# Two PSUM banks for the first score pass and three for the second, with the sequence gate inside layer 1's loop and the rank product two steps later

### Which function is being tuned?

```python
def _combine_weights(logits):
    vals, idx = jax.lax.top_k(logits, K)
    w = jax.nn.softmax(vals, axis=-1)
    onehot = (idx[..., None] == jnp.arange(E)).astype(w.dtype)
    return jnp.sum(w[..., None] * onehot, axis=-2)

def _seq_moe(h, gw, gb, w1, b1, w2, b2):
    cw = _combine_weights(h.mean(axis=1) @ gw + gb)
    ...
for l in range(L):
    x = x + _attn(_ln(x, ln1_w[l], ln1_b[l]), wq[l], wk[l], wv[l], wo[l], ...)
    h = _ln(x, ln2_w[l], ln2_b[l])
    moe = _token_moe if l % 2 == 0 else _seq_moe
    x = x + moe(h, gate_w[l], gate_b[l], e_w1[l], e_b1[l], e_w2[l], e_b2[l])
```

### What was edited?

The first pass gets two banks and the second three. In layer 0 the rank product goes from step 9 to step 11 of a body, the gate's steps behind it and part of the scatters with it. In layer 1 each of the first seven batches is normalised (GpSimd), transposed (TensorE) and scaled and summed (ScalarE) in the body two after its own; six of the results are written to DRAM and read back when the attention's stacks are free. The gate is computed for seven sequences in the last body and for the eighth behind the first experts.

```diff
         def first_banks(ph):
-            return 3
+            return 2
 ...
+            def spill_hidden(b):
+                sp.wait_ge(tok["hT_ready"], Q0 + b + 1)
+                sp.dma_start(hT_dram[b], w1_sb[:, 4 + b % 2, :]).then_inc(seq["hT_spilled"], 16)
+
+            def load_hidden(batches_):
+                sp.wait_ge(layer[1].s["scores_k"], (2 * NB - 1) * UNITS)
+                for b in range(*batches_):
+                    sp.wait_ge(seq["hT_spilled"], (NB - 2) * 16)
+                    sp.dma_start(hT_all[:, b * S:(b + 1) * S], hT_dram[b]).then_inc(seq["hT_loaded"], 16)
 ...
-            sp.wait_ge(seq["picked"], 1)
+            sp.wait_ge(tok["finished"], NB)
+            sp.wait_ge(layer[1].s["av_done"], (2 * NB - 1) * STEPS)
             def fill_slots(j):
+                sp.wait_ge(seq["picked"], 2 if isinstance(j, int) and j else 1)
 ...
-            SCATTER_STEPS = (12, 13, 14, 15)
-            SCATTER_STEPS_NEXT = (0, 2, 10, 11)
+            SCATTER_STEPS = (13, 14, 15)
+            SCATTER_STEPS_NEXT = (0, 2, 10, 11, 12)
 ...  (GpSimd, in the bodies)
+                            if ph is layer[1] and i >= NB + 2 and k < 2:
+                                route_normalise(i - 2, k)
+                            if ph is layer[1] and i == 2 * NB and k == 9:
+                                sequence_gap(0)
-                            if routed_at(ph, i, 1) and k == 15:
+                            if ph is not outer and i >= ph.first_batch + 1 and k == 15:
                                 route_rstd(i - 1)
 ...  (ScalarE)
+            def sequence_affine(b):
+                act.wait_ge(tok["xT_ready"], Q0 + b + 1)
+                if b >= NB - 2:
+                    act.wait_ge(layer[1].s["scores_k"], (2 * NB - 1) * UNITS)
+                dst = w1_sb[:, 4 + b % 2, :] if b < NB - 2 else hT_all[:, b * S:(b + 1) * S]
+                act.activation(dst, MA[:, :], ACT.Identity, bias=cols[:, LN2B + 1:LN2B + 2],
+                               scale=cols[:, LN2W + 1:LN2W + 2], accum_out=hsum[:, b:b + 1]).then_inc(tok["hT_ready"], 1)
+                                if n == 1 and k == 6 and ph is layer[1] and i >= NB + 2:
+                                    sequence_affine(i - NB - 2)
+                    if isinstance(j, int) and n == 1:
+                        sequence_affine(NB - 1)
 ...  (VectorE)
+            SEQ_GATE = (8, 12, 15)
-            GATE_PIECES = {..., (9, 0): 4, (10, 0): 5, (10, 1): 6, (10, 2): 7, (10, 3): 8, (11, 0): 9}
+            GATE_PIECES = {..., (9, 0): 4, (12, 0): 5, (12, 1): 6, (12, 2): 7, (12, 3): 8, (13, 0): 9}
+                            if ph is layer[1] and i == 2 * NB and k in SEQ_GATE:
+                                sequence_gate(0, SEQ_GATE.index(k))
-            for n in range(NB * TC):
-                dve.bn_aggr(mv_all[:, n, :], stats_all[:, n, :]).then_inc(seq["aggregated"], 1)
 ...
+                    if isinstance(j, int) and slot < 3:
+                        sequence_gate(1, slot)
 ...  (TensorE)
+                            if ph is layer[1] and i >= NB + 2 and k == 5:
+                                take("A")
+                                route_T(i - 2)
+                                freed["A"] = (tok["hT_ready"], R0 + i - 1)
+                            if ph is layer[1] and i == 2 * NB and k == 7:
+                                take("A")
+                                sequence_logits(0)
+                            if ph is layer[1] and i == 2 * NB and k == 14:
+                                take("B")
+                                sequence_spread(0)
-                                if k == 9:
+                                if k == 11:
                                     take("A")
                                     route_rank(i - 2)
-            for b in range(NB):
-                pe.wait_ge(seq["xn_ready"], Q0 + b + 1)
-                wait(pe, seq["hT_ready"], Q0 + b - 1 if b > 1 else 0)
-                transposed((MA, MB)[b % 2], seq_xn[b % 2]).then_inc(seq["xT_ready"], 1)
+                    if isinstance(j, int) and n == 1:
+                        take("A")
+                        route_T(2 * NB - 1)
```

More of the change, by code:

```diff
@@ L228, in adaln_block @@
         blk_row = sb("blk_row", [1, NTAB], I32)
[L229 to L233, removed]
         hsum = sb("hsum", [P, NB])
@@ L252, in adaln_block @@
         k_dram = nc.dram_tensor("k_parts_dram", [2, NPROD, P // 2, S], BF16, kind="Internal").ap()
+        hT_dram = nc.dram_tensor("seq_hidden_input_dram", [NB - 2, P, S], F32, kind="Internal").ap()
         routed = nc.dram_tensor("routed_rows_dram", [ROWS, P], F32, kind="Internal").ap()
@@ L329, in adaln_block @@
         seq = {n: sem(f"s_{n}") for n in (
-            "mv_chain", "aggregated", "rstd_chain", "rstd_ready", "gate_chain",
+            "gate_chain", "hT_spilled", "hT_loaded",
             "both_ready", "both_B", "picked",
@@ L341, in adaln_block @@
         SLOT_DMAS = 4
+        HEAD = NB - 1
         def rows_shifted(ph, g):
@@ L530, in body @@
                         next_ready("spill_q", i, q, cur, nxt)
+                        if ph is layer[1] and NB + 2 <= i < 2 * NB:
+                            spill_hidden(i - NB - 2)
                         if cur:
@@ L537, in body @@
                             shift_rows(ph, i, q, 2)
+                        if ph is layer[1] and i >= 2 * NB - 1:
+                            load_hidden((0, 2) if i < 2 * NB else (2, NB - 2))
                     batches(sp, ph, body)
@@ L603, in _ @@
             fill_slots(0)
-            with sp.Fori(1, NB // 2) as j:
+            with sp.Fori(1, NB // 2 - 1) as j:
                 fill_slots(j)
+            fill_slots(NB // 2 - 1)
         @block.gpsimd
@@ L702, in route_normalise @@
                 if piece == 0:
-                    wait(pool, x_rows_out[b % 2], b // 2 * (16 * 2 * TC) + (0 if b % 2 else FILLED) if b > 1 else 0)
+                    if b < NB:
+                        wait(pool, x_rows_out[b % 2], b // 2 * (16 * 2 * TC) + (0 if b % 2 else FILLED) if b > 1 else 0)
                     wait(pool, tok["xT_ready"], R0 + b - 1 if b > 1 else 0)
-                    pool.tensor_tensor(t, tokens(yr, b), mean_var2[:, :, 0:1].to_broadcast([P, TC, P]), ALU.subtract)\
+                    if b >= NB + 2:
+                        wait(pool, seq["hT_spilled"], (b - NB - 1) * 16)
+                    pool.tensor_tensor(t, tokens(yr, b % NB), mean_var2[:, :, 0:1].to_broadcast([P, TC, P]), ALU.subtract)\
                         .then_inc(tok["rstd_chain"], 1)
@@ L737, in route_scatter, with sequence_gap @@
                     .then_inc(x_rows_out[b % 2], 16)
+            def sequence_gap(m):
+                r = slice(0, (HEAD, 1)[m])
+                wait(pool, seq["gap_ready"], NB + 1 + m)
+                pool.tensor_tensor(gap_exp[r, 0:1], e_const[r, 0:1], gap[r, 0:1], ALU.pow).then_inc(seq["gap_exp"], 1)
             FETCH_STEPS = (0, 1, 2, 9, 10, 11, 14, 15)
-            SCATTER_STEPS = (12, 13, 14, 15)
-            SCATTER_STEPS_NEXT = (0, 2, 10, 11)
+            SCATTER_STEPS = (13, 14, 15)
+            SCATTER_STEPS_NEXT = (0, 2, 10, 11, 12)
             def attention(ph):
@@ L843, in body @@
                                 if k in SCATTER_STEPS:
-                                    route_scatter(i - 2, SCATTER_STEPS.index(k))
-                                    if i == NB:
-                                        route_scatter(i - 2, SCATTER_STEPS.index(k) + 4)
+                                    n = SCATTER_STEPS.index(k)
+                                    for m in range(3 * n, min(3 * n + 3, 2 * TC)) if i == NB else (n,):
+                                        route_scatter(i - 2, m)
                             if routed_at(ph, i, 3) and k in SCATTER_STEPS_NEXT:
-                                route_scatter(i - 3, SCATTER_STEPS_NEXT.index(k) + 4)
+                                route_scatter(i - 3, SCATTER_STEPS_NEXT.index(k) + 3)
                             if k == 2 and cur:
@@ L933, in _ @@
             run1()
[L934 to L941, removed]
+            route_normalise(2 * NB - 1, 0)
+            route_normalise(2 * NB - 1, 1)
+            sequence_gap(1)
             def finish(b):
@@ L1131, in _ @@
             run1()
-            act.wait_ge(layer[1].s["residual_done"], 2 * NB)
-            for b in range(NB):
-                act.wait_ge(seq["xT_ready"], Q0 + b + 1)
-                act.activation(hT_all[:, b * S:(b + 1) * S], (MA, MB)[b % 2][:, :], ACT.Identity, bias=cols[:, LN2B + 1:LN2B + 2],
-                               scale=cols[:, LN2W + 1:LN2W + 2], accum_out=hsum[:, b:b + 1]).then_inc(seq["hT_ready"], 1)
+            act.wait_ge(layer[1].s["av_done"], 2 * NB * STEPS)
             def seq_experts(j):
@@ L1258, in route_stats @@
                 for piece in range(TC + 1):
-                    statistics(piece, yr, b, stats2, mean_var2, tok["mv_chain"], tok["stats_done"], R0 + b)
```

(100 more changed lines are left out.)

### Where does the old version spend its time?

How to read it: one execution, slowest core, us unless ns; L and a number is a source line. 1 busy time by engine, 2 the same in 40 slices (tenths; PEclk the granted TensorE clock), 3 DMA queues, 4 the chain that set the end, 5 groups by cost and what they waited for, 6 DMA issues and landing times. The chain is left out here.

```text
span 1727.6 us, 34739 instructions
## 1 busy us (share of the span) xinstructions
PE 1424.1 (82%) x9799; PEld 727.2 (42%) x9799; DVE 1155.5 (67%) x3992; ACT 948.2 (55%) x2082; POOL 731.1 (42%) x880
## 2 busy tenths in 40 slices
PE   5688888888867998999995599915889999994996
PEld 2123333233223444444443588802344444442675
DVE  4688888998918889988882111107988998863343
ACT  2177677777744666665653355502656666662442
POOL 5213223232424457776656311066666655421122
PEclk9999999999988999998997799956999999996998
DMA  3643433334313332233300344324333333300331
GB/s 79 173 113 105 124 75 90 102 105 123 74 50 75 75 74 53 65 74 82 84 15 31 101 135 134 115 62 95 79 73 73 88 83 75 76 2 17 107 102 44
DMA packets 92496, 142.52 MB, mean 82 GB/s; under 512 B 15351, under 2 KB 79054, under 8 KB 87438
## 3 DMA queue, kind: packets, MB, share of 16 engines
q1 hardware_dynamic: 84046, 102.04, 25.6%
q0 software_dynamic: 8272, 38.42, 6.7%
HBM read 90.44 MB, written 66.85 MB: 91 GB/s over the span
## 5 line engine op out<-in xcount | busy, mean ns | idle before, releaser
L1015 ACT ACTIVATE work<-bank 128x512 f32<-128x512 f32 (+3 forms) x1536 | 677.5, 492 | 417.6 <-PE bank L1752 408.2
L1737 PE MATMUL bank<-stacks 48*128 48x512 bf16 (+4 forms) x1536 | 476.4, 342 | 81.2 <-DVE row_max L1360 34.8
L1360 DVE CUSTOM_DVE_ANT_0 bank<-bank,mask_q 128x512 f32<-128x512 f32 (+3 forms) x1024 | 480.0, 509 | 90.4 <-PE bank L1737 71.6
L1752 PE MATMUL bank<-stacks 50*128 50x512 bf16 (+4 forms) x1536 | 468.1, 337 | 68.9 <-ACT work L1015 50.2
L1363 DVE TENSOR_REDUCE row_max<-bank 128x1 f32<-128x512 f32 x512 | 324.0, 681 | 59.3 <-PE bank L1737 57.9
L1767 PE MATMUL bank<-work,Vt 128*32 128x512 f32 (+3 forms) x3072 | 334.8, 508 | 12.0 <-ACT av_sb L1021 7.6
L1752 PEld LDWEIGHTS bank<-stacks 128*128 128x128 bf16 (+1 forms) x1536 | 140.0, 100 | 422.4 <-ACT work L1015 323.8
L801 POOL TENSOR_SCALAR_AFFINE_SELECT work<-work 128x512 f32<-128x512 f32 x256 | 162.5, 635 | 300.4 <-ACT work L1015 299.4
L1737 PEld LDWEIGHTS bank<-stacks 112*128 112x128 bf16 (+1 forms) x1536 | 139.4, 98 | 176.1 <-DVE row_max L1360 80.2
L1360 DVE DVE_READ_ACCUMULATOR2_ANT row_max<- 128x1 f32 x1024 | 141.8, 138 | 0.1
L1513 DVE TENSOR_TENSOR work<-bank,qk_f 128x256 f32<-128x256 f32 x39 | 16.6, 425 | 151.0 <-PE bank L1889 151.0
(11 more groups left out here) (228 smaller groups left out, 1737.4 us busy)
## 6 DMA issues: line engine op xcount, KB each, us to landing
stacks<-q_parts_dram SPq DMA_DIRECT2D x48, 384.0 KB, 5.4
stacks<-k_parts_dram SPq DMA_DIRECT2D x48, 384.0 KB, 5.4
work<-in_L_ffn_e_w_dram POOLq DMA_DIRECT2D x39, 256.0 KB, 2.9
q_parts_dram<-q_parts SPq DMA_DIRECT2D x48, 192.0 KB, 2.7
w_sb<-in_L_ffn_e_w_dram SPq DMA_DIRECT2D x32, 256.0 KB, 2.9
q_parts_dram<-q_parts SPq DMA_DIRECT2D x48, 128.0 KB, 2.6
stacks<-shift SPq DMA_DIRECT2D x384, 2.0 KB
k_parts_dram<-k_parts SPq DMA_DIRECT2D x32, 192.0 KB
```

Source lines behind the costliest of these rows:

```text
L1015: act.activation(probs(ph, step)[:, second_head(ph, n), :], bank_k(ph, u)[:, 0:w], ACT.Exp, scale=SCALE).then_inc(s["exp_done"], 1)
L1360: dve.tensor_tensor_reduce(bank_q(ph, v)[:, 0:w], bank_q(ph, v)[:, 0:w], mask_q[:, S - w:S], 1.0, NEG, ALU.add, ALU.max, row_max[:, at:at ...
L1737: pe.matmul(bank_q(ph, v)[:, 0:w], queries[rows_, h // 2, c * P:(c + 1) * P], Ks[q][rows_, h // 2, 0:w], start=True, stop=True).then_inc(s ...
L1752: pe.matmul(bank_k(ph, u)[:, 0:S - lo], Ks[q][rows_, h // 2, c * P:(c + 1) * P], queries[rows_, h // 2, lo:S], start=True, stop=True).then ...
```

### How fast was the old version?

| | |
|---|---|
| time, median of 3 | 1740.97 us |
| the profiled execution: its time, its span | 1729.16 us, 1727.6 us |
| outer phase, 200 to 400 us | VectorE about 89% busy, TensorE 87%, ScalarE 73% |
| layer 0, 600 to 900 us | TensorE 91%, VectorE 86%, ScalarE 62%, GpSimd 65% |
| layer 1, 1200 to 1400 us | TensorE 91%, VectorE 89%, ScalarE 63%, GpSimd 63% |
| 1550 to 1600 us | TensorE 23.3 us of 50, granted clock 0.66 |
| row maximum in the outer phase (timeline at 312.8 us) | six in 3.67 us |
| four weighting products of an outer step (timeline) | 1.06 us |
| four transposes of one batch at full clock (timeline) | 1.09 us |

### Did it help?

The kernel now needs 2.3% more time.

The kernel after took 1777.14 us, the median of four runs (1772.93 to 1783.92); the kernel before took 1739.12 in its four. The ratio is 1.0232 with a 95% interval of 1.0197 to 1.0267: slower by 2.3%.

The account below looks back on a forecast made before the run. Bound by three attention phases, where TensorE feeds VectorE maxima and ScalarE exponentials through five banks, and a serial stretch before the sequence experts. 1741 - 21 + 9 - 8 + 22 + 19 - 6 = 1756; predicted 1754 us, range 1705 to 1792.

Parts of the forecast that it names:

- The serial stretch behind layer 1: Between layer 1's last residual and the first sequence-expert product: computing seven sequences' gate earlier moves that product from 1598.1 to near 1577, minus 21 us.
- The gate's work in layer 1's bodies: Seven batches moved into layer 1's bodies cost TensorE 1.09 us of transposes each, beside GpSimd and ScalarE work: plus 9 us.
- The later rank: In layer 0, moving the rank later takes away the waits for the running counts: minus 8 us.
- The banks in the outer phase: With two first-pass banks VectorE starves once a step in the outer phase, 0.17 us in each of 128 steps: plus 22 us.
- The banks in the layers: One unit less of slack in the layers, 0.3 us in each of 64 groups of four steps: plus 19 us.
- exponential waits that would vanish: In the layers, TensorE's waits for exponentials disappear with the new bank split: minus 6 us.
- The reason given: Two banks hold about 1.2 us of maxima; four weighting products and the next score pair take as long or longer, starving VectorE.
- The strongest way to the other side: Outer-phase exponential waits, some 42 us, held VectorE up too; the third bank returns half, the gate's gain stays whole: 1700 us.

### Why the prediction had the direction and missed the size

**The main cause is the bank that the first score pass lost.** With three and two banks put back, and the rest of the change kept, the kernel took 1717.83 us against 1777.14: the bank split costs 59.3 us, 3.5%. Put into the kernel before without the rest of the change, the new bank split cost 74.3 us, at a lower mean granted clock (0.911 against 0.935). The rest is worth 1.1% the other way (ratio 0.989, interval 0.983 to 0.995).

The forecast was 1754 us, as 1741 - 21 + 9 - 8 + 22 + 19 - 6 with a little taken off. The time, 1777.14, is inside the range of 1705 to 1792, but the loss was put at 13 us and was 38. Step by step:

**The serial stretch behind layer 1 (minus 21 us) was right.** It was read as the time from the last residual to the first expert product, less the small gate and the loads that must stay. It went from 30.9 to 9.7 us. The experts behind it, with the eighth sequence's transposes and gate now among them, took 132.0 us in place of 129.5 (131.6 with the banks put back).

**The gate's work in layer 1's bodies (plus 9 us) was right in the sum, and in its working by luck.** With three and two banks the stretch from the layer's first to its last residual took 318.8 us in place of 307.8: plus 11.0. But four transposes were priced at 1.09 us, which is what the trace before shows at granted clock 0.50 (at 1578.56 us). At full clock they take 0.60, as here in the kernel after:

```profile
1618.24 0.60 PE L1653 MATMUL bank<-ident,w_sb 128*128 128x128 f32 x4
```

And 10.8 of the 11.0 us stand in the first three bodies, at granted clocks of 0.94, 0.93 and 0.93 in place of 0.93, 0.96 and 1.00; the next three, at 1.00 in both kernels, differ by -0.6 to +0.6 us. How much of it is the gate's work and how much the clock stays open.

**The later rank (minus 8 us, for waits on the running counts) was right for the bodies and wrong in the sum.** Layer 0's bodies took 9.4 us less with three and two banks (333.5 to 324.1), and the waits went. Not all of it is the rank's: 4.0 us stand in one body whose granted clock was 0.90 before and 1.00 in this kernel, and the one body at 1.00 in both took the same 48.7 us. And 6.3 us came back at once, from the last residual to the first token expert (43.1 to 49.4 us). The scatters had moved with the rank, so GpSimd reached the last batch's statistics later. This is its line for them, before and then after; layer 0's last residuals were at 932.9 and 966.1 us:

```profile
939.32 0.25 POOL L695 TENSOR_SCALAR var_eps<-mean_var 128x4 f32<-128x4 f32 x1
```

```profile
976.46 0.25 POOL L710 TENSOR_SCALAR var_eps<-mean_var 128x4 f32<-128x4 f32 x1
```

That is 6.4 us behind the residual before and 10.4 after (10.4 too with the banks put back), on a path that TensorE waits for: 4.0 of the 6.3 us. The rest lies behind the routed rows' arrival, where TensorE ran at granted clock 0.50 for longer.

**The banks in the outer phase (plus 22 us) were right in size:** 514.1 to 534.8 us, plus 20.7. The term was 0.17 us a step, 2.7 us a body of 16 steps, and the bodies at granted clock 1.00 grew by 1.8 to 2.6 us. In part the sum came out by luck: two bodies ran at 0.87 and 0.94 in the kernel after and took 63.7 and 57.3 us beside 56.0 and 53.3, some 7 us more than the growth of two bodies at 1.00 (an estimate from these rows). In the slower of them VectorE also waited 5.4 us for nothing that the profile shows, in place of 2.8.

**The banks in the layers are the term that was mis-sized.** It was 19 us for both layers, 0.3 us for each of 64 groups of four steps, less 6 for exponential waits that would vanish: 13. Measured were 14.7 us between layer 0's first and last residual, 12.0 in layer 1's, and 7.8 from the outer phase's last residual to layer 0's first, where 117 of layer 0's 512 first-pass products stand: 34.5. By bodies it is plainer. The term gave each of the 16 bodies 1.2 us, and at granted clock 1.00 the bodies grew by 2.0 to 3.1 us, in the layers as much as in the outer phase or more. The 6 us did not come back either, as is shown below. The whole bank term was 22 + 13 = 35 us and measured 59.3, and this is where the missing time of the forecast lies. The other terms together were put at minus 20 and measured minus 15 (beside a kernel before that took 1732.97 us in that round, in place of 1739.12; so the two sums give 44 us and not 38).

**The reason given was too narrow, as far as the runs show.** The prediction had VectorE starve once a step behind the four weighting products of the attention. The timeline shows TensorE held back at another piece of work as well. Below is one place of an outer body with two banks (the kernel after), and then with three; both begin at the same VectorE operation.

```profile
327.04 0.17 DVE L1443 SCALAR_TENSOR_TENSOR shift_tok<-row_max,shift_tok 128x16 bf16<-128x16 f32 x1
...
329.40 0.39 PE L1781 MATMUL bank<-stacks 48*128 48x512 bf16 x1 [0.31 <-DVE row_max L1430]
...
329.87 0.85 DVE L1210 BATCH_NORM_STATS2 stats<-xr 128x6 f32 x4
330.00 0.39 PE L1781 MATMUL bank<-stacks 48*128 48x512 bf16 x1
330.32 1.06 PE L1811 MATMUL bank<-work,Vt 128*32 128x512 f32 x8
...
331.89 0.39 PE L1781 MATMUL bank<-stacks 48*128 48x512 bf16 x1 [0.19 <-DVE row_max L1430]
...
332.49 0.39 PE L1781 MATMUL bank<-stacks 48*128 48x512 bf16 x1
```

```profile
309.90 0.18 DVE L1443 SCALAR_TENSOR_TENSOR shift_tok<-row_max,shift_tok 128x16 bf16<-128x16 f32 x1
...
312.27 0.38 PE L1781 MATMUL bank<-stacks 48*128 48x512 bf16 x1
...
312.74 0.85 DVE L1210 BATCH_NORM_STATS2 stats<-xr 128x6 f32 x4
312.76 1.06 PE L1811 MATMUL bank<-work,Vt 128*32 128x512 f32 x8
313.76 0.39 PE L1796 MATMUL bank<-stacks 50*128 50x512 bf16 x1
```

VectorE's statistics start 2.83 and 2.84 us behind that operation, so VectorE is at the same point in both. TensorE is not: with three banks it has issued the fourth first-pass product 2.37 us behind it and the weighting products 2.86 us, and with two banks 2.96 and 3.28 us. After the statistics it still waits for a maximum at 331.89. So with a bank less TensorE doesn't run ahead while VectorE does something else, and comes to its own long blocks later. At this place VectorE itself loses nothing: its next maxima start 4.13 and 4.14 us behind that operation. Over the whole body, which grew by 2.6 us, it waited 4.6 us for scores in place of 3.7. That wherever one engine has a long piece the other has less in store is the reading of one place, and not shown for the rest.

How much of the 59.3 us belongs to the weighting block and how much to the rest stays open. A split of the block doubled TensorE's time in it instead of halving it, and a bf16 block (0.62 us in place of 1.06) left the gap between the bank splits at 63.9 us, but with the outer phase's granted clock down to about 0.6 in both.

**The strongest way to the other side was that the removed waits for exponentials, some 42 us in the outer phase, would return half of themselves.** They returned next to nothing. With two banks for each pass and the fifth idle the kernel took 1784.44 us, so the third second-pass bank returned 7.3 us by the medians, which is not clear of the noise (the intervals of the two ratios, 1.0265 to 1.0399 and 1.0197 to 1.0267, touch), and a body at granted clock 1.00 took the same with it and without it. This is the fourth outer body with two and two banks; it took 55.1 us with two and three and 52.5 with three and two:

```profile
320.30:375.30 55.00, 50.69 (x332) 17.98 (x330) 48.53 (x101) 38.99 (x73) 15.74 (x17) 1.00 0.37 97
```

In the kernel before ScalarE was 73% busy in the outer phase (200 to 400 us) and VectorE 89%. With the third bank TensorE's waits for exponentials fell from 28.3 to 9.6 us and its waits for maxima rose from 9.4 to 25.8.

### What carries over to other kernels?

Where one engine feeds two others through a shared pool of banks, try the spare bank first with the one that is nearest to saturated, not with the one that shows the longest waits. Here a wait for the slack engine moved elsewhere when it was removed (28.3 to 9.6 us, and the bodies at full clock took the same time); a bank less for the busy one cost 66.6 us. Measure the parts of a mixed change singly: the gate and rank were worth 15 us, and the banks that came with them cost 59. And compare stages body by body at the same granted clock: three terms of this forecast looked right in the sum, and what they were compared with was in part a difference of clock.

### What did the runs show of the hardware that was not expected?

Products of 32 stationary columns on different 32 output partitions run side by side: two took 1.05 us and four 1.06 us (f32, 512 columns, granted clock 1.00). Issuing the four as two and two made the kernel before 158 us slower (1732.97 to 1890.61). The Trainium skill, page "TensorEngine Tiling (Array Packing)", section Key Properties, says that different tiles can execute their weight loads and matmuls in parallel; the trace agrees with 1.05 against 1.06 us.

Less work on TensorE made the attention slower. With the weighting products in bf16 the mean granted clock of the outer phase fell from 0.98 to 0.61, that is from the higher level of 2.4 GHz nearly throughout to the lower one of 1.2 GHz for most of the time. TensorE's work was the same as before except that the block of f32 products, 1.06 us in every step, had become one of bf16 products with half the records. The kernel with three and two banks went from 1717.83 to 1782.44 us. The Trainium skill, page "TensorE: Matmul & The Clock Gate", section "Part 1: The HAM clock gate", says that the array's clock follows how busy the engine has been. The busy share does not show it in these traces, with 86% of the outer phase at 0.98 and 89% at 0.61, where each product also takes longer; why the clock fell stays open.
